# Another order for the first loads, and the weight casts spread over 60 slots instead of 24

**Profile.** One profiled execution on the slowest core, in us unless ns is written; L12 is line 12 of the kernel. 1 busy time (PEld: TensorE's weight loads), 2 busy tenths in 40 slices (PEclk: granted clock), 3 DMA queues, 4 the chain that ended last, 5 costly groups with the idle time before them and its releaser, 6 DMA issues.

```text
span 1741.2 us, 27196 instructions; the slowest of 8 cores (1729.6 to 1741.2 us)
## 1 busy us (share of the span) xinstructions
PE 1575.6 (90%) x9112; PEld 768.5 (44%) x9216; DVE 596.6 (34%) x1413; ACT 571.8 (33%) x1730; POOL 107.9 (6%) x127
## 2 busy tenths in 40 slices
PE   1596795899999996499999999999999999999998
PEld 1243353455555553244444444444444444444443
DVE  2324573567677677311111111121121121121211
ACT  1376483778788775111011011010010110110110
POOL 3101121211111000000000000000000000000000
PEclk9898798999999997799999999999999999999999
DMA  9949999984535523393210400300301201202001
GB/s 185 158 95 119 201 159 175 165 221 135 138 118 140 128 86 98 120 332 141 85 37 1 121 1 13 109 1 25 97 0 47 75 1 55 67 0 73 25 1 49
DMA packets 115558, 165.35 MB, mean 95 GB/s; under 512 B 71648, under 2 KB 71648, under 8 KB 113632
## 3 DMA queue, kind: packets, MB, share of 16 engines
q1 hardware_dynamic: 104288, 136.34, 27.3%
q0 software_dynamic: 11136, 27.27, 12.0%
HBM read 140.51 MB, written 69.21 MB: 120 GB/s over the span
## 4 chain that ended last, share of the span: by engine, by line
PE 57%; DMA 0%; SPq 0%; issue 0%; DVE 0%; DVEq 0%
PE pG L671 19%; PE pU L677 19%; PE pD L690 19%; DMA wgu_s<-d_wgu 0%; SPq L625 0%; DVE yt L722 0%; DVEq L721 0%; SPq L640 0%
## 5 line engine op out<-in xcount | busy, mean ns | idle before, releaser
L702 ACT ACTIVATE sg<-pG 128x512 bf16<-128x512 f32 x192 | 114.7, 598 | 834.6 <-PE pG L671 834.6
L671 PE MATMUL pG<-x2s,wgu_s 128*128 128x512 bf16 x1536 | 364.5, 380 | 14.5 <-DMA wgu_s<-d_wgu 14.5
L677 PE MATMUL pU<-x2s,wgu_s 128*128 128x512 bf16 x1536 | 363.2, 379 | 0.0
L690 PE MATMUL pD<-wd_s,hT 128*128 128x512 bf16 x1504 | 329.8, 379 | 1.7
L714 DVE SCALAR_TENSOR_TENSOR hT<-pU,sg 128x512 bf16<-128x512 f32 x192 | 132.8, 692 | 551.2 <-PE pU L677 551.2
L671 PEld LDWEIGHTS pG<-x2s,wgu_s 128*128 128x128 bf16 x1536 | 150.5, 98 | 196.7 <-issue 16.4
L677 PEld LDWEIGHTS pU<-x2s,wgu_s 128*128 128x128 bf16 x1536 | 150.5, 98 | 181.8 <-issue 1.0
L690 PEld LDWEIGHTS pD<-wd_s,hT 128*128 128x128 bf16 x1536 | 150.3, 98 | 181.2
L433 ACT ACTIVATE A<-pS,nmx 128x128 bf16<-128x128 f32 x512 | 180.3, 379 | 43.7 <-DVE nmx L492 36.8
L296 PE MATMUL pJ<-WvS,xnT 128*128 128x512 bf16 x496 | 127.5, 403 | 45.6 <-ACT Vn L407 35.8
L722 DVE SCALAR_TENSOR_TENSOR yt<-pD,yt 128x512 f32<-128x512 f32 x64 | 44.3, 692 | 287.2 <-PE pD L690 287.2
(11 more groups left out here) (42 smaller groups left out, 853.6 us busy)
## 6 DMA issues: line engine op xcount, KB each, us to landing
xt<-x SPq DMA_DIRECT2D x32, 512.0 KB, 8.5
xr<-x SPq DMA_DIRECT2D x32, 512.0 KB, 5.1
d_x<-xr SPq DMA_DIRECT2D x32, 512.0 KB, 4.7
yt<-d_x SPq DMA_DIRECT2D x32, 512.0 KB, 3.5
y<-yt SPq DMA_DIRECT2D x32, 512.0 KB, 3.7
d_wgu<-wgu POOLq DMA_DIRECT2D x24, 512.0 KB, 12.2
wgu_s<-d_wgu SPq DMA_DIRECT2D x24, 512.0 KB, 17.4
d_V<-Vn SPq DMA_DIRECT2D x64, 128.0 KB, 4.8
```

Of the source, the lines that this page charges most:

```text
L671: mm = t.matmul(pG[h % 2][:], wgu[:, h, 0, j * 128:(j + 1) * 128], x2[s % 2][:, :, j * 128:(j + 1) * 128], start=(j == 0), stop=(j == 7))
L677: mm = t.matmul(pU[h % 2][:], wgu[:, h, 1, j * 128:(j + 1) * 128], x2[s % 2][:, :, j * 128:(j + 1) * 128], start=(j == 0), stop=(j == 7))
L690: mm = t.matmul(pD[n % 4][:], hT[:, k, tb * 128:(tb + 1) * 128], wds[:, k, half * 512:(half + 1) * 512], start=(k == 0), stop=(k == 23))
L702: a.activation(sg[i % 2][:], pG[i % 2][:], AF.Silu, bias=0.0, scale=DEQ).then_inc(s_silu, 1)
```

**Old kernel.**

| | before |
|---|---|
| time, median of 3 | 1743.99 us (1743.45 to 1795.81) |
| the profiled execution: its time, its span | 1742.74 us, 1741.2 us |
| TensorE matmul busy | 1575.6 us (90%) |
| VectorE, ScalarE, GpSimd busy | 596.6, 571.8, 107.9 us |
| PE busy in tenths, 40 slices of 43.5 us | 1596795899999996499999999999999999999998 |
| DMA busy in tenths, same slices | 9949999984535523393210400300301201202001 |
| packets under 512 B | 71648 of 115558 |
| the first phase ends at about | 720 us |

**Reference program.**

```python
def layer(x):                      # x: (4, 8192, 1024) f32
    n = layernorm(x)
    Q, K, V = [(n @ W.T).reshape(b, s, 16, 64) for W in (Wq, Wk, Wv)]
    scores = einsum('bshd,bstd->bsht', Q, K) / sqrt(64)
    x = x + einsum('bsht,bstd->bshd', softmax(scores), V).reshape(b, s, 1024) @ Wfc.T
    n = layernorm(x)
    h = silu(n @ wg.T) * (n @ wu.T)          # wg, wu: (3072, 1024) int32 / 127
    return x + h @ wd.T                      # wd: (1024, 3072) int32 / 127
```

**Patch.** SyncE now issues x tiles 0 to 3 at once; tiles 2 and 3 go to the buffers xr[0] and xr[1], which nothing else uses yet. Then come four transfers that write the mask rows of KT and QT from a small tile mk (before, VectorE wrote them with four operations of 2.28 us each). Then two stores of V, then a wait for both halves of Wk, x tiles 4 and 5, the other two stores of V, x tile 6, the load of V, and tiles 7 to 10. TensorE does the transposes of tiles 4 to 7 among the Q chunks and no longer among the V chunks, and ScalarE's order follows. The first pair of weight casts is issued in slot 2 and the others one in two and a half slots, so that the last goes out in slot 60; a pair still moves 1.5 MB of int32 into 0.75 MB of bf16.

```diff
@@ -154,7 +154,10 @@
         nm = [sb(f"nm{i}", [128, 1], F32) for i in range(4)]
         lg = [sb(f"lg{i}", [128, 1], F32) for i in range(4)]
         rs = [sb(f"rs{i}", [128, 1], F32) for i in range(4)]
-        io1, io2 = xr[0][:, 0:128], xr[1][:, 0:128]
+        io1, io2 = [OT[i][:, 0:2, :].rearrange("p a b -> p (a b)").bitcast(F32)
+                    for i in range(2)]
+
+        mk = sb("mk", [128, 2, 128])
 
         pJ = [e_(nc.psum_tensor(f"pJ{i}", [128, 512], F32)) for i in range(2)]
         pF = e_(nc.psum_tensor("pF", [128, 512], F32))
@@ -170,6 +173,8 @@
         s_const = s_("const")
         s_w = [s_(f"w{i}") for i in range(4)]
         s_xl = [s_(f"xl{i}") for i in range(2)]
+        s_xf = s_("xf")
+        s_mask = s_("mask")
         s_xr = [s_(f"xr{i}") for i in range(3)]
         s_x1st = [s_(f"x1st{i}") for i in range(3)]
         s_x2st = [s_(f"x2st{i}") for i in range(2)]
@@ -199,8 +204,14 @@
             @blk.sync
             def _(sy):
                 def load_x(m):
-                    if m >= 2:
-                        sy.wait_ge(s_xn, ln_no[1, m - 2] + 1)
+                    if m in (2, 3):
+
+                        sy.dma_start(xr[m - 2][:],
+                                     x_in[m * 128:(m + 1) * 128, :]).then_inc(s_xf, 16)
+                        return
+                    if m >= 4:
+
+                        sy.wait_ge(s_xn, ln_no[1, m - 4 if m < 6 else m - 2] + 1)
                     sy.dma_start(xt[m % 2][:],
                                  x_in[m * 128:(m + 1) * 128, :]).then_inc(s_xl[m % 2], 16)
 
@@ -208,6 +219,8 @@
                     if m >= 3:
                         sy.wait_ge(s_xn, ln_no[2, m - 3] + 1)
                         sy.wait_ge(s_x1st[m % 3], 16 * (m // 3))
+                    elif m < 2:
+                        sy.wait_ge(s_xn, ln_no[1, m + 2] + 1)
                     rows = x_in[m * 128:(m + 1) * 128, :].rearrange("(i w) d -> w i d", w=16)
                     sy.dma_start(xr[m % 3][:], rows).then_inc(s_xr[m % 3], 16)
 
@@ -237,13 +250,26 @@
                         sy.wait_ge(s_AV, 8 * (s - 1))
                     sy.dma_start(V2[s % 2][:], d_V[s % 2]).then_inc(s_v2l[s % 2], 16)
 
-                for m in range(LN_FRONT):
+                for m in range(4):
                     load_x(m)
-                for b in range(4):
-                    store_v(0, b)
+                sy.wait_ge(s_const, 2)
+                for i in range(2):
+                    for n, XT in enumerate((KT, QT)):
+                        one = bass.AP(mk[:].tensor, mk[:].offset + 64 * 256 + n * 128,
+                                      [[256, 8], [0, 64], [1, 128]])
+                        sy.dma_start(XT[i][64:72], one).then_inc(s_mask, 16)
+                store_v(0, 0)
+                store_v(0, 1)
+
+                sy.wait_ge(s_w[1], 32)
+                load_x(4)
+                load_x(5)
+                store_v(0, 2)
+                store_v(0, 3)
+                load_x(6)
                 load_v2(0)
-                load_x(9)
-                load_x(10)
+                for m in range(7, 11):
+                    load_x(m)
                 for s, k in SLOTS:
                     if k in (1, 2, 3, 4) and s + 1 < 8:
                         store_v(s + 1, k - 1)
@@ -298,7 +324,7 @@
 
                 def scores(u):
                     s, c = u // 8, (u % 8) * 8
-                    t.wait_ge(s_const, 2)
+                    t.wait_ge(s_mask, 64)
                     t.wait_ge(s_pjev, 24 * (s + 1))
                     for g in range(8):
                         if g % 4 == 0 and u:
@@ -343,12 +369,12 @@
                 t.wait_ge(s_const, 1)
                 for m in range(4):
                     transposes(m, 1, m)
+                for q in range(16):
+                    qkv(q)
                 for i in range(4):
-                    qkv(2 * i)
-                    qkv(2 * i + 1)
+                    qkv(16 + 2 * i)
+                    qkv(17 + 2 * i)
                     transposes(4 + i, 1, 4 + i)
-                for q in range(8, 24):
-                    qkv(q)
                 for s, k in SLOTS:
                     u, v, f = unit_at(s, k), unit_behind(s, k), fc_at(s, k)
                     chunks = list(qkv_at(s, k))
@@ -439,15 +465,22 @@
                 a.wait_ge(s_init, 1)
                 rstd(0)
                 for m in range(4):
-                    rstd(m + 1)
+                    if m < 3:
+                        rstd(m + 1)
                     evict_xT(m, 1, m)
+                for q in range(14):
+                    evict_qkv(q)
+                rstd(4)
+                evict_qkv(14)
+                rstd(5)
+                evict_qkv(15)
+                rstd(6)
                 for i in range(4):
-                    rstd(5 + i)
-                    evict_qkv(2 * i)
-                    evict_qkv(2 * i + 1)
+                    evict_qkv(16 + 2 * i)
+                    if i < 2:
+                        rstd(7 + i)
+                    evict_qkv(17 + 2 * i)
                     evict_xT(4 + i, 1, 4 + i)
-                for q in range(8, 24):
-                    evict_qkv(q)
                 for s, k in SLOTS:
                     u = unit_at(s, k)
                     chunks = list(qkv_at(s, k))
@@ -466,9 +499,12 @@
             def _(v):
                 def stats(n, kind, m):
                     i = n % 4
-                    if kind == 1:
+                    if kind == 1 and m in (2, 3):
+                        src = xr[m - 2]
+                        v.wait_ge(s_xf, 32)
+                    elif kind == 1:
                         src = xt[m % 2]
-                        v.wait_ge(s_xl[m % 2], 16 * (m // 2 + 1))
+                        v.wait_ge(s_xl[m % 2], 16 * max(1, m // 2))
                     else:
                         src = xr[m % 3]
                         v.wait_ge(s_res, 2 * m + 2)
@@ -530,15 +566,13 @@
                 v.wait_ge(s_init, 1)
                 v.tensor_tensor(ident[:], io1, io2, ALU.is_equal).then_inc(s_const, 1)
                 v.wait_ge(s_const, 1)
+                one = bass.AP(ident[:].tensor, ident[:].offset + 64 * 128 + 64,
+                              [[128, 8], [0, 16], [1, 8]])
+                v.tensor_copy(mk[64:72, 0].rearrange("p (t c) -> p t c", c=8), one)
+                v.tensor_scalar(mk[64:72, 1].rearrange("p (t c) -> p t c", c=8), one,
+                                -1.0, BIG, ALU.add, ALU.mult).then_inc(s_const, 1)
                 for n in range(LN_FRONT):
                     stats(n, 1, n)
-                one = bass.AP(ident[:].tensor, ident[:].offset + 64 * 128 + 64,
-                              [[128, 8], [0, 1024], [1, 8]])
-                for i in range(2):
-                    v.tensor_copy(KT[i][64:72].rearrange("p g (t c) -> p (g t) c", c=8), one)
-                    mk = v.tensor_scalar(QT[i][64:72].rearrange("p g (t c) -> p (g t) c", c=8),
-                                         one, -1.0, BIG, ALU.add, ALU.mult)
-                mk.then_inc(s_const, 1)
                 for s, k in SLOTS:
                     u, b = unit_at(s, k), unit_behind(s, k)
                     if u is not None:
@@ -563,7 +597,10 @@
                     gp.wait_ge(s_stat, n + 1)
                     if n >= 3:
                         gp.wait_ge(s_xT, n - 2)
-                    src = xt[m % 2] if kind == 1 else xr[m % 3]
+                    if kind == 1:
+                        src = xr[m - 2] if m in (2, 3) else xt[m % 2]
+                    else:
+                        src = xr[m % 3]
                     gp.tensor_scalar(xn[n % 3][:], src[:], nm[i][:, 0:1], rs[i][:, 0:1],
                                      ALU.add, ALU.mult).then_inc(s_xn, 1)
 
@@ -581,10 +618,11 @@
                 for n in range(LN_FRONT):
                     apply(n, 1, n)
                 casts = 0
-                for s, k in SLOTS:
+                for slot, (s, k) in enumerate(SLOTS):
                     if ln_stats_at(s, k):
                         apply(ln_no[ln_stats_at(s, k)], *ln_stats_at(s, k))
-                    if casts < 24:
+
+                    if slot >= 2 and casts < 24 and 5 * casts <= 2 * (slot - 2):
                         gp.dma_start(d_wgu[:, casts], wgu_in[:, casts]).then_inc(s_wgu, 16)
                         gp.dma_start(d_wd[:, casts], wd_in[:, casts]).then_inc(s_wdc, 16)
                         casts += 1
```

**Outcome.** The kernel now needs 3.1% less time.

The changed kernel takes 1689.9 us (median of 4, 1688.44 to 1694.79). The ratio to the kernel before is 0.9689, 95% interval 0.9671 to 0.9706: 3.1% faster. The prediction was 1688 us in a range of 1664 to 1714.

A forecast was written before the change was run, and what follows sets the result against it. TensorE was taken to bound the kernel wherever data is there, so only its idle time in the first 400 us could be won: 1744 - 42 (casts) - 14 (start) = 1688 us, range 1664 to 1714.

The forecast's parts named there:

- The casts' term: From 160 to 400 us TensorE loses 60 us; spreading casts wins back 45, costs perhaps 5 later, leaving 42 us.
- The start's term: At the start, projections stall 17.32 us on the first V store; of 17 us there, 14 us counted as won.
- most of that stall stays: First V store: issued some 24 us earlier but sharing engines with Wk, Wq and Wf, so most of 17.32 us remains.
- The late tiles: Among the Q chunks: x tiles 6 to 8, requested only in the K chunks, may hold ScalarE up; no size given.
- The strongest way to the other side: Mask packets and V stores crawl, late x tiles stall Q chunks, casts delay V stores; some 20 us added: 1765 us.

**Why the prediction was right, and which of its terms were wrong.**

The forecast of 1688 us was 2 us from the measured 1689.9 us, but by two errors that cancel, and so close a hit is luck. It put the casts at 42 us and the start at 14 us, a sum of 56 us. With the casts alone changed the kernel took 1686.1 us, 58 us less, and the new start on top of that cost 4 us, a sum of 54 us. The stages split it a little otherwise: 63.7 us won in the slots (the stretch from the first scores to the second phase) and 9.5 us lost ahead of them on the slowest cores, 57.6 and 6.3 us on the mean of the eight.

**The main cause** is the spacing of the weight casts. With that alone changed the kernel took 1686.1 us against 1744 before; with the new load order alone it took 1747.6 us. The stretch from the first scores to the second phase fell from 627.2 to 563.5 us, and it follows the density of the casts: 627 us with a pair of casts (1.5 MB read, 0.75 MB written) in each slot, 592 us with one in 1.5 slots, 564 us with one in 2.5. It isn't their number, nor that they come early: the same 24 pairs in three bursts of one per slot, the first of them two slots later than before and the last in slot 49, took 1740.2 us.

**How dense casts cost time.** The mean DMA share over the slots is the same before and after, by these two windows, of before and of after (columns as in the other windows):

```profile
111.90:739.10 627.20, 523.85 (x4263) 290.25 (x4329) 395.48 (x1116) 418.42 (x1468) 89.27 (x101) 0.92 0.66 142
```

```profile
121.40:684.90 563.50, 520.66 (x4330) 286.20 (x4329) 392.97 (x1116) 417.80 (x1468) 89.31 (x103) 0.97 0.67 159
```

What differs is the time for which the share is full: from 160 to 400 us it was 0.92 to 1.03 before and is 0.68 to 0.80 after. While it was full, stores and loads that TensorE needs landed late. DMA issues from 160 to 400 us, before and then after (KB each, median us to landing):

```profile
xr<-x SPq DMA_DIRECT2D x13, 512.0 KB, 8.2
xt<-x SPq DMA_DIRECT2D x12, 512.0 KB, 9.9
d_x<-xr SPq DMA_DIRECT2D x11, 512.0 KB, 14.6
...
d_V<-Vn SPq DMA_DIRECT2D x25, 128.0 KB, 8.4
```

```profile
xt<-x SPq DMA_DIRECT2D x14, 512.0 KB, 5.7
d_x<-xr SPq DMA_DIRECT2D x14, 512.0 KB, 7.2
...
xr<-x SPq DMA_DIRECT2D x13, 512.0 KB, 5.8
...
d_V<-Vn SPq DMA_DIRECT2D x26, 128.0 KB, 5.6
```

And SyncE, which issues everything in one order, passed the delay on. In the kernel before its longest waits in the same stretch were for the x1 stores, ahead of the next residual load; before and then after:

```profile
SPq L210 <- DMA d_x<-xr: 77.4, 10, 22.0
```

```profile
SPq L221 <- DMA d_x<-xr: 28.3, 10, 7.2
```

TensorE met the delay at two places in the slots of the kernel before, 111.9 to 650 us: behind the residual loads, through VectorE's order (AT), and at the V chunks.

```profile
PE pO L325 <- DVE AT L511: 31.7, 2, 18.0
PE pJ L296 <- ACT Vn L407: 15.9, 3, 8.4
```

The worst case in the kernel before, in its timeline: the issue of one V store holds SyncE for 14.05 us, the residual load behind it goes out at 167.86 us, VectorE waits 19.06 us for it, and TensorE 18.03 us for VectorE.

```profile
153.76 14.05 SPq L228 DMA_DIRECT2D d_V<-Vn  x1
...
167.86 3.42 SPq L212 DMA_DIRECT2D xr<-x  x1
...
177.31 0.69 DVE L528 TENSOR_TENSOR xr<-pF,xr 128x512 f32<-128x512 f32 x1 [19.06 <-DMA xr<-x]
...
178.86 0.64 PE L325 MATMUL pO<-AT,V 128*64 128x64 bf16 x16 [18.03 <-DVE AT L511]
```

**The casts' term, right in kind, too small in size.** The forecast measured 60 us lost between 160 and 400 us, as the time that its matmuls took beyond their time at the rate of the quieter stretch behind it, and that was measured well: the casts alone brought 58 us, the stages of the full change show 57.6 to 63.7. What was mis-sized is "I expect 45 of the 60 us back; the casts that now fall between 400 and 600 us cost perhaps 5". All of it came back, and the cost was under 1 us from 400 to 500 us (817 weight loads of TensorE, 823 before). I had taken the loss as roughly proportional to the cast load. But almost none was left at the shares of the full change, 0.68 to 0.80 from 160 to 500 us. My reading is that stores then land within the slack of the two Vn buffers; the bursts fit it, where TensorE stalled only after some 60 us at a share of 0.87 to 1.05, but no run shows it by itself. The same thinking failed me the other way at one pair in 1.5 slots, which cost 23 to 28 us where I forecast at most 8: at a share of 0.95 the x1 stores took 14.0 us to landing.

**The start's term, wrong in sign.** The forecast had the projections begin 17 us earlier and 14 us kept, though "most of that stall stays" on the first V store. They did begin 14.3 us earlier (24.61 against 38.88 us). The first V store was issued 17.8 us earlier (35.2 against 53.0 us) and not 24, for the issue of the four mask transfers held SyncE until 35.1 us. The stall didn't merely stay, it grew from 17.3 to 28.2 us, since its end isn't set by when the V store is issued. It goes with the end of the weight loads: the last half of Wf landed at 71.3 us before and at 63.2 us after, and the waits ended at 72.3 and 65.2 us. With Wq and Wf held back until the first stores had landed the wait ended at 46.35 us, which shows that the loads in the queue hold the store; with the mask transfers taken away it ended at 64.4 us, so they aren't the cause. Behind the stall the projections were 7 us ahead and lost 17 more. The 8 Q chunks took 26.3 us in place of 14.0. Some 2 us of that are the transposes now among them; TensorE waited 7.0 us for Q evictions, for x tiles 6 to 8 are requested so late that ScalarE waits for their statistics between them, and part of its matmuls ran at a lower granted clock (0.50 from 99.5 to 102.9 us, where one took 631 ns in place of 379). The late tiles the forecast had named but not priced. The granted clock stood at 0.50 from 45 to 65 us, while TensorE idled, and at 0.79 from 100 to 120 us. The 9.5 us on the slowest core came to 4 us in the time, by the runs with and without the new start.

The strongest way to the other side was 1765 us: small packets crawling among the weights, late x tiles stalling Q, and casts that delay V stores in twice as many slots. The V stores did crawl and Q did stall at the start, where it cost 4 us of the time; in the slots TensorE waited 0.7 us for V chunks from 121.4 to 600 us.

How the two kinds of packets shared the engines at the start: from 35.2 to 63.2 us, while the first V stores and the weight loads were both in flight, the DMA engines of the kernel after carried 2193 packets of the casting queue (GpSimd's, here the weight loads; 4.33 MB) and 3064 of SyncE's (V stores and what was left of the mask rows; 0.53 MB), 1.4 of SyncE's to one. A packet of the casting queue took 0.194 us (94.9% of 16 x 28.0 us over 2193) and one of SyncE's 0.021 us (14.7%, over 3064). By my estimate from these two, a small packet that waits for one of the others waits nine times its own length. In what order an engine took them wasn't shown.

**What to carry to other kernels.**

Background transfers are to be spaced by the share of the DMA engines they leave free, not by when there is room to issue them: 24 pairs of casts at a share of 0.92 to 1.03 cost 23 to 64 us, the same 24 at 0.7 to 0.8 next to nothing, and a mean over the phase (0.66 and 0.67) doesn't tell the two apart. At this kernel's start the wait for the V stores (about 126 bytes a packet, 0.51 MB in 4064 packets from 110 to 120 us of the kernel before) ended only when the weight loads (about 2 KB a packet, 4.33 MB in 2193) had landed, at 65.2 us against 63.2, so issuing the stores 18 us earlier gained nothing by itself; with the loads that weren't needed yet held back, the wait ended 19 us sooner. And when a stall is shortened, price the next one: that repair cut a stall from 28 to 8 us, and late x tiles took back nearly all of it (the first scores came 1.4 us sooner). Stage times of one core mislead by several us too: the slowest core showed 9.5 us lost at the start, the mean of eight 6.3, the times 4.

**What the runs showed of the hardware.**

In the kernel after, the issue of one V store transfer (128 KB) held SyncE for 0.57 us at the least, 0.67 us in the median of 64, and for 19.2 us at the most, from 40.3 us, where the DMA share was 1.06 (37.8 to 66 us). What stood behind it in program order went out late: x tiles 4 and 5 at 64.2 us, although both halves of Wk, for which they wait, had landed by about 37 us.

After the stall of 28.19 us on the first V store the granted clock was 0.50 (65.94 to 69 us), and the first 16 matmuls of 128x512 took 6.05 us, eight of them 634 ns each in the median; at 85.63 us, at a granted clock of 1.00, 16 took 3.62 us and one 379 ns. So that stall cost 2.4 us more than its length. That the clock does it isn't shown: the first nine of the projections, 24.61 to 28.1 us, also took 634 ns in the median, and there the granted clock reads 1.00.

With the masks on VectorE, one GpSimd operation on a tile of 128x1024 took 6.77 us (from 19.23 us) next to the four VectorE operations of 8x8192 bf16 (18.29 to 28.14 us); on the tile ahead of it, from 17.36 us, and on the same tile in the kernel after it took 1.19 us.
